# Split weights halved over two steps, and table scatters spread evenly, in the first expert layer

## The chip, the cores and the metric

The kernel runs as one program on one core of a Trainium2 chip. The metric is the device time of one execution in microseconds (us); lower is better. TensorE (PE) does the matmuls, VectorE (DVE) and ScalarE (ACT) the elementwise work, GpSimd (POOL) the indirect DMAs, and SyncE (SP) issues the plain DMAs. Each engine runs its own instructions in the order in which they are written, and engines wait for each other by semaphores.

## The reference, cut to what matters

Four residual parts run one after the other on 4 x 1024 rows of 256 values: cross attention to 77 context rows, a mixture of 8 experts with two chosen per token, a 16-head cross attention, and a mixture of experts with fixed capacity. The change lies in the second part:

```python
scores = jnp.einsum('td,ed->te', xf, gate_w)
probs = jax.nn.softmax(scores, axis=-1)
weights, idx = jax.lax.top_k(probs, 2)
weights = weights / jnp.sum(weights, axis=-1, keepdims=True)
x1 = jax.nn.silu(jnp.einsum('td,efd->tef', xf, w1))
x3 = jnp.einsum('td,efd->tef', xf, w3)
out_all = jnp.einsum('tef,edf->ted', x1 * x3, w2)
expert_outs = jnp.take_along_axis(out_all, idx[:, :, None], axis=1)
result = jnp.einsum('tkd,tk->td', expert_outs, weights)
```

The third part multiplies by its own matrices (Wk, Wv, Wq, Wo) and by the context; these are loaded and split while the second part runs.

## The kernel before, in words

**Numbers as two halves.** An f32 operand of a matmul is carried as two f16 tiles: a high part (ACT: scaled and cast) and a low part (DVE: scaled value minus high part, one SCALAR_TENSOR_TENSOR). Three matmuls make a product (`mm3`, lines 124 to 126).

**The expert layer.** The tokens' choices are sorted into 39 blocks (`NB0`) of 256 rows, each of one expert. A table in DRAM (`tab`) holds, for each place in a block, the token and its weight. GpSimd writes it with indirect DMAs (`scatter_tile`, line 374: two per tile of 128 tokens). The first twelve blocks (`NBE`) need only the first five of eight groups of tokens; the last three groups are twelve tiles, numbered 0 to 11 here. Tiles 0 and 1 are scattered ahead of the block loop, the others inside it as `LATE_SCATTERS` says (line 960), at the place of `late_scatter` in the loop.

**The block loop.** Every engine runs `pipeline(...)`: at step s it does, in the order of its list, each piece of work for block s - lag. The first steps are written out, so that steps may differ. The lists are:

- SP: table of block s (`load_table`, lines 931 to 942), then a piece for block s - 2 (`load_piece`, 945 to 957).
- GpSimd: gather of block s (L970, two indirect DMAs of 128 rows), late scatters, add of block s - 3 (L980, two accumulating indirect DMAs).
- TensorE: first half of the up projections of block s - 2 (psG, psU), transposes of block s - 1 (psX), second half of block s - 2, down projection of block s - 3 (psY).
- ScalarE: silu of half 0 of block s - 2, high rows of block s - 1 (`bxh`, L1038), silu of half 1, results of block s - 3 (`yo`, L1052), high piece for block s - 1 (L1063).
- VectorE: hidden of half 0 of block s - 2 (three operations, L1079, L1082, L1084), low rows of block s - 1 (`bxl`, L1070), hidden of half 1, low piece for block s - 1 (L1095).

Where a step is numbered below, it is this s. At step s the first up projection on TensorE needs the low rows and the hidden values of half 0 that VectorE made at its step s - 1.

**The pieces.** Five operands of the next part are loaded and split beside blocks 10 to 14 (`FIRST_PIECE`, `PIECES`): ctx1 (231 KB), wk1 and wv1 (768 KB each, two regions), wq1 and wo1 (1 MB each, one region). So piece i is made high and low at step 11 + i, and its load stands in SP's list at step 12 + i. All five pass through one staging tile `raw1`. A piece is loaded into it once the low part of the piece before is done, which this line says, with b_w1l counting finished low parts:

```python
wait(sp, b_w1l, i)
```

ScalarE waits for the load ahead of the high part, VectorE for the high part ahead of the low part.

**The table's second part.** Before the table of block 12, SP waits until the list of late blocks is made and every scatter has landed. The pieces' loads come behind this wait:

```python
if isinstance(j, int) and j == NBE:
    sp.wait_ge(s_blk, EARLY_STEPS + LATE_STEPS)
    sp.wait_ge(s_sct[1], 16 * 2 * GT * (NG - GE))
```

Of the kernel before, what the change touches and what calls it, by code (L numbers as in the profile page):

```python
# [27 lines left out]
ALU = mybir.AluOpType  # L28
# [3 lines left out]
P = 128  # L32
# [27 lines left out]
NB0 = (2 * B * S + E * (BR - 1)) // BR  # L60
# [5 lines left out]
def wait(e, sem, value):  # L66

    if not isinstance(value, int) or value > 0:
        e.wait_ge(sem, value)
# [17 lines left out]
def pipeline(e, n, depth, work, unroll=2, straight=False):  # L87

    def step(j, phase):
        for lag, fn in work:
            item = j - lag
            if isinstance(item, int) and not 0 <= item < n:
                continue
            fn(item, (phase - lag) % unroll)

    first = depth + 1  # L100
    turns = (n - first) // unroll
    if turns < 2 or straight:
        turns = 0
    for j in range(min(first, n + depth - 1)):
        step(j, j % unroll)
    if turns:
        with e.Fori(0, turns) as u:
            for c in range(unroll):
                step(u * unroll + (first + c), (first + c) % unroll)
    for j in range(first + turns * unroll, n + depth - 1):  # L110
        step(j, j % unroll)
# [34 lines left out]
def program(nc, a, out, tab, n0_rows, x1_rows, n_rows):  # L146
    ctx = ExitStack()
    with ctx:
        def sb(name, shape, dt=F32, on=ctx, side=None):
            return on.enter_context(nc.sbuf_tensor(name, shape, dt, side=side))  # L150
# [505 lines left out]
        def attn0_vector(dve):  # L656
# [178 lines left out]
            def early_list(g, par):  # L835
                if g != GE - 1:
# [37 lines left out]
        HP = H // 2  # L874
# [9 lines left out]
        PIECES = [("ctx1", "ctxT", NKEY, SK), ("wk1", "wk1", H * DH, SW), ("wv1", "wv1", H * DH, SW),  # L884
                  ("wq1", "wqT1", D, SW), ("wo1", "wo1", D, SW)]
        tiles_of = {"ctx1": 2, "wk1": 2, "wv1": 2, "wq1": HP, "wo1": HP}
        split1 = {name: [sb(f"{name}{part}", [P, tiles_of[name] * cols], F16, r2, "right") for part in "hl"]
                  for name, _, cols, _ in PIECES}
        r3 = ExitStack()
        raw1 = sb("raw1", [P, HP * D], F32, r3, "right")  # L890
        r3.close()
        e0.close()

        def regions(i):

            name, _, cols, _ = PIECES[i]
            n = tiles_of[name]
            return [(P, 0, n * cols)] if n == HP else [(P, 0, cols), (DC - P, cols, 2 * cols)]
# [21 lines left out]
        b_w1h = sem("b_w1h")  # L920
        b_w1l = sem("b_w1l")

        FIRST_PIECE = 10
        PEEL = FIRST_PIECE + len(PIECES)

        def piece_of(j):
            i = j - FIRST_PIECE if isinstance(j, int) else -1
            return i if 0 <= i < len(PIECES) else None

        def ffn0_sync(sp):  # L930
            def load_table(j, par):
# [3 lines that stand above are left out]
                    for n in range(2):  # L935
                        sp.wait_ge(s_n0[n], 16 * (NG // 2))
                    sp.dma_start(gts1[:], a["gate1"]).then_inc(b_w1, 16)
                    sp.dma_start(bo[:], a["bo1"]).then_inc(b_w1, 16)
                if not isinstance(j, int) or j >= 2:
                    sp.wait_ge(b_tab[par], 16 * (j // 2))  # L940
                row = sp.value_load(blkrow[0:1, bass.ds(j, 1)], min_val=0, max_val=E * REG)
                sp.dma_start(tabs[:, bass.ds(j, 1), :, :].rearrange("p j n c -> p (j n) c"),
                             tab[bass.ds(row, BR), :].rearrange("(n p) c -> p n c", p=P)).then_inc(b_tab[par], 16)

            def load_piece(j, par):
                i = piece_of(j)
                if i is None:
                    return
                name, src, cols, _ = PIECES[i]
                wait(sp, b_w1l, i)  # L950
                for rows, c0_, c1_ in regions(i):
                    if tiles_of[name] == HP:
                        sp.dma_start(raw1[:].rearrange("p (k d) -> p k d", d=D), a[src].rearrange("(k p) d -> p k d", p=P))\
                          .then_inc(b_w1, 16)
                    else:
                        sp.dma_start(raw1[0:rows, c0_:c1_], a[src][(c0_ // cols) * P:(c0_ // cols) * P + rows, :])\
                          .then_inc(b_w1, 16)
            pipeline(sp, NB0, PEEL + 1, [(0, load_table), (2, load_piece)])

        LATE_SCATTERS = {1: (2,), 2: (3, 4), 3: (5,), 4: (6,), 5: (7,), 6: (8,), 7: (9,), 8: (10,), 9: (11,)}  # L960

        def ffn0_gpsimd(pool):
            def gather(j, ph):
# [19 lines left out]
            def late_scatter(j, ph):  # L983
                for n in LATE_SCATTERS.get(j, ()):
                    g, k = GE + n // GT, n % GT
# [81 lines left out]
        def ffn0_vector(dve):  # L1067
            def rows_low(j, par):
                dve.wait_ge(b_xh, j + 1)
                dve.scalar_tensor_tensor(bxl[:, par, :, :], psX[par][:, :, :], SX, bxh[:, par, :, :],  # L1070
                                         ALU.mult, ALU.subtract).then_inc(b_xl, 1)

            def hidden(half):
                def run(j, par):
                    if half == 0:
                        wait(dve, b_y, j - 1)
                    f = slice(half * HF, (half + 1) * HF)
                    dve.wait_ge(b_sil[half], j + 1)
                    dve.scalar_tensor_tensor(hid[:, half, :, :], psU[half][:, :, :], SH / (SX * SW), sil[:, half, :, :],  # L1079
                                             ALU.mult, ALU.mult).then_inc(b_hid[half], 1)  # L1080
                    dve.wait_ge(b_hid[half], 2 * j + 1)
                    dve.tensor_copy(hh[:, par, f, :], hid[:, half, :, :]).then_inc(b_hid[half], 1)  # L1082
                    dve.wait_ge(b_hid[half], 2 * j + 2)
                    dve.tensor_tensor(hl[:, par, f, :], hid[:, half, :, :], hh[:, par, f, :], ALU.subtract)\  # L1084
                       .then_inc(b_hl[half], 1)
                return run

            def low_piece(j, par):
                i = piece_of(j)
                if i is None:  # L1090
                    return
                name, _, _, scale = PIECES[i]
                dve.wait_ge(b_w1h, i + 1)
                for rows, c0_, c1_ in regions(i):
                    ins = dve.scalar_tensor_tensor(split1[name][1][0:rows, c0_:c1_], raw1[0:rows, c0_:c1_], scale,  # L1095
                                                   split1[name][0][0:rows, c0_:c1_], ALU.mult, ALU.subtract)
                ins.then_inc(b_w1l, 1)
            late = Chain(dve, s_blk, EARLY_STEPS, 1)
            late.steps = LATE_STEPS
            cols = slice(NBE, NB0)  # L1100
            done = done_of(NB0 - NBE)

            def late_list(j, par):
                if not isinstance(j, int):
                    return
                if j == 0:
                    dve.wait_ge(s_row, 4 * NG - 2)
                    late(dve.tensor_scalar(most[:, 1:E + 1], cum[:], float(NBE), None, ALU.min))
                    late(dve.tensor_tensor(taken[:, 0:E], most[:, 1:E + 1], most[:, 0:E], ALU.subtract))
                    late(dve.tensor_tensor(cnt[:], base[:], reg8[:], ALU.subtract))  # L1110
                    block_counts(dve, late)
                if j == 1:
                    experts_of(dve, late, done, start, cols)
                    late(dve.scalar_tensor_tensor(mj[:, cols], iotaj[:, 0:NB0 - NBE], taken[:, 0:1], mj[:, cols], ALU.add, ALU.subtract))
                    late(dve.tensor_scalar(lt[:, cols], ej[:, cols], float(E), float(BR), ALU.is_lt, ALU.mult))
                    late(dve.tensor_tensor(mj[:, cols], mj[:, cols], lt[:, cols], ALU.mult))
                    place_blocks(dve, late, cols)
                    late.end()
            pipeline(dve, NB0, PEEL, [(2, hidden(0)), (1, rows_low), (2, hidden(1)), (1, low_piece), (2, late_list)])

        l0.close()

# [125 lines left out]
        def prep_tensor(pe):  # L1248
            cth, ctl = split1["ctx1"]
            pe.wait_ge(b_w1h, len(PIECES))  # L1250
            pe.wait_ge(b_w1l, len(PIECES))
            for turn, (name, psum) in enumerate((("wk1", psM), ("wv1", psN))):
                wh, wl = split1[name]
                for m in range(HP):
# [1144 lines left out]
```

## Time and profile before

| | |
|---|---|
| median of 3 runs | 1408.33 us (1406.64 to 1409.36) |
| profiled execution | 1407.95 us |
| its span | 1406.2 us |
| PE busy | 1297.4 us (92%) |
| DVE busy | 911.0 us (65%) |
| ACT busy | 761.5 us (54%) |
| POOL busy | 627.0 us (45%) |

The span is the time from the first to the last instruction; 1.75 us of the profiled execution lie around it. Times in the trace count from the start of the span. The block loop of the first expert layer takes the stretch from about 161 us to 510 us. Busy shares are averages over all four parts, so what a step costs is read from the stretch in which it stands: which wait ends last there. Operations of DVE and ACT overlap by up to 0.1 us at their ends.

### The profile page before, as it was taken

The numbers are of one execution on the slowest core, as the hardware profiler recorded it, in microseconds if no ns is written. First come the engines' busy times: TensorE is split into PE (matmuls) and PEld (weight loads), VectorE is DVE, ScalarE is ACT, GpSimd is POOL, SyncE is SP. The second block draws the span as 40 slices with busy tenths as digits, with TensorE's granted clock in tenths as the row PEclk, the third lists the DMA queues.
The fourth block names the chain that finished last, engine by engine and source line by source line (L and its number), as shares of the span: only waits on it lengthen the run. The fifth ranks groups of instructions, "written<-read, shape, count | busy, mean of one in ns | idle before, by whom it ended". The sixth has DMA issues, their size and how long they took to land.

```text
span 1406.2 us, 29217 instructions
## 1 busy us (share of the span) xinstructions
PE 1297.4 (92%) x9858; PEld 975.7 (69%) x9859; DVE 911.0 (65%) x2128; ACT 761.5 (54%) x2315; POOL 627.0 (45%) x664
## 2 busy tenths in 40 slices
PE   7966699999999999899999985899999999999997
PEld 3755588879999968788888773356656666566555
DVE  2887664565555577778776885777776555566651
ACT  3775332432332365988887752655645555555551
POOL 2177678666666540454444433133333333333113
PEclk8675599999999999999999996999999999999999
DMA  4657444654334351100210103244444444444322
GB/s 146 213 163 184 96 50 56 122 109 67 63 60 64 63 142 40 39 32 32 91 39 24 34 31 93 106 120 121 121 121 124 150 158 148 126 130 129 108 45 31
DMA packets 81546, 133.17 MB, mean 95 GB/s; under 512 B 24662, under 2 KB 71260, under 8 KB 76316
## 3 DMA queue, kind: packets, MB, share of 16 engines
q1 hardware_dynamic: 51132, 93.92, 20.1%
q0 software_dynamic: 29312, 37.57, 16.5%
q8 instruction: 61, 1.00, 0.3%
q14 instruction: 49, 0.40, 0.1%
q10 hardware_dynamic: 992, 0.27, 0.1%
HBM read 95.08 MB, written 36.65 MB: 94 GB/s over the span
## 4 chain that ended last, share of the span: by engine, by line
PE 70%; DVE 10%; DMA 6%; issue 5%; POOL 5%; ACT 2%; SPq 0%; POOLq 0%; ACTq 0%; DVEq 0%
PE psG L124 5%; PE psG L126 5%; PE psG L125 5%; PE psU L124 5%; PE psU L126 5%; PE psU L125 5%; PE psYb L124 4%; PE psYb L125 4%; PE psYb L126 4%; DMA stage<-in_w 3%; PE psP L1798 2%; PE psS L124 2%; PE psS L125 2%; PE psS L126 2%; PE psOL L126 2%
## 5 line engine op out<-in xcount | busy, mean ns | idle before, releaser
L2118 POOL DMA_INDIRECT out_x<-yo,gidx x64 | 100.2, 1566 | 324.0 <-ACT yo L2220 310.8
L2268 DVE SCALAR_TENSOR_TENSOR hid<-psU,sil 128x512 f32<-128x512 f32 x128 | 88.4, 691 | 167.2 <-ACT sil L2209 166.7
L980 POOL DMA_INDIRECT x_rows<-yo,tabs x78 | 124.7, 1599 | 91.7 <-ACT yo L1052 68.0
L1720 ACT ACTIVATE pr<-psS,mx 128x77 f32<-128x77 f32 x512 | 158.8, 359 | 5.2 <-DVE mx L1889 5.2
L2209 ACT ACTIVATE sil<-psG 128x512 f32<-128x512 f32 x128 | 76.4, 597 | 118.1 <-PE psU L126 118.1
L126 PE MATMUL psYb<-W1dh,hl 128*128 128x256 f16 x512 | 139.6, 273 | 0.0
L125 PE MATMUL psYb<-W1dl,hh 128*128 128x256 f16 x512 | 139.6, 273 | 0.0
L124 PE MATMUL psYb<-W1dh,hh 128*128 128x256 f16 x512 | 139.6, 273 | 0.0
L1079 DVE SCALAR_TENSOR_TENSOR hid<-psU,sil 128x512 f32<-128x512 f32 x78 | 53.8, 690 | 127.3 <-ACT sil L1043 127.2
L1720 ACT ACTIVATION_READ_ACCUMULATOR pr<-psS,mx 128x1 f32 x512 | 123.6, 242 | 0.0
L1043 ACT ACTIVATE sil<-psG 128x512 f32<-128x512 f32 x78 | 46.5, 596 | 134.2 <-PE psU L126 132.2
L970 POOL DMA_INDIRECT bx<-n_rows,tabs x78 | 84.6, 1084 | 26.0 <-issue 22.6
L1651 POOL TENSOR_SCALAR rs<-mv 128x1 f32<-128x1 f32 x64 | 14.2, 222 | 180.8 <-DVE mv L1849 180.7
L2103 POOL DMA_INDIRECT gx<-n_rows,gidx x64 | 68.4, 1068 | 47.4 <-DVE gxl L2261 23.6
L124 PE MATMUL psG<-bxh,Wh 128*128 128x256 f16 x312 | 85.7, 275 | 3.9 <-DVE bxl L1070 3.9
L2220 ACT ACTIVATE yo<-psYb,gsc 128x256 f32<-128x256 f32 x64 | 26.8, 470 | 115.1 <-PE psYb L126 115.1
L124 PE MATMUL psOL<-N,pt 128*128 128x256 f16 x320 | 87.3, 273 | 0.7 <-DVE pt L1872 0.7
L125 PE MATMUL psOL<-N,pt 128*128 128x256 f16 x320 | 87.2, 273 | 0.0
L126 PE MATMUL psOL<-N,pt 128*128 128x256 f16 x320 | 87.2, 273 | 0.0
L2281 DVE TENSOR_TENSOR hl<-hid,hh 128x512 f16<-128x512 f32 x128 | 87.2, 681 | 0.0
L125 PE MATMUL psG<-bxl,Wh 128*128 128x256 f16 x312 | 85.7, 275 | 0.0
L126 PE MATMUL psG<-bxh,Wl 128*128 128x256 f16 x312 | 85.7, 275 | 0.0
(407 smaller groups left out, 4331.1 us busy)
## 6 DMA issues: line engine op xcount, KB each, us to landing
w1u<-in_w SPq DMA_DIRECT2D x16, 2048.0 KB, 7.4
w1d<-in_w SPq DMA_DIRECT2D x16, 1024.0 KB, 9.7
stage<-in_w SPq DMA_DIRECT2D x8, 1536.0 KB, 8.9
X<-in_x SPq DMA_DIRECT2D x8, 512.0 KB, 8.6
n_rows<-xc SPq DMA_DIRECT2D x8, 512.0 KB, 9.0
x_rows<-X SPq DMA_DIRECT2D x8, 512.0 KB, 10.2
X<-x_rows SPq DMA_DIRECT2D x8, 512.0 KB, 8.0
out_x<-X SPq DMA_DIRECT2D x32, 128.0 KB, 1.7
```

Source lines behind the costliest of these rows:

```text
L124: pe.matmul(o, lh, rh, start=first, stop=False)
L125: pe.matmul(o, lh, rl, start=False, stop=False)
L126: return pe.matmul(o, ll, rh, start=False, stop=stop)
L970: pool.indirect_dma_start(bx[:, par, n, :], None, n0_rows[:, :], bass.IndirectOffsetOnAxis(tabs[:, j, n, 0:1], 0)).then_inc(b_in[par], 16)
L980: pool.indirect_dma_start(x1_rows[:, :], bass.IndirectOffsetOnAxis(tabs[:, j, n, 0:1], 0), yo[:, par, n, :], None, compute_op=ALU.add).the ...
L1079: dve.scalar_tensor_tensor(hid[:, half, :, :], psU[half][:, :, :], SH / (SX * SW), sil[:, half, :, :], ALU.mult, ALU.mult).then_inc(b_hid[ ...
L1720: ins = act.activation(pr1[:, par, h * LK:(h + 1) * LK], psS1[:, q, i * LK:(i + 1) * LK], ACT.Exp, bias=mx1[:, h:h + 1], scale=1.0 / (SX * ...
L2103: pool.indirect_dma_start(gx[:, j % 2, n, :], None, n_rows[0:2 * S * (j // E + 1), :], bass.IndirectOffsetOnAxis(gidx[:, half, col:col + 1 ...
L2118: pool.indirect_dma_start(out_rows[:, :], bass.IndirectOffsetOnAxis(gidx[:, half, col:col + 1], 0), yo1[:, j % 2, n, :], None, compute_op= ...
L2209: act.activation(sil1[:, f % 2, :], psG1[f % 2][:], ACT.Silu, scale=1.0 / (SX * SW)).then_inc(d_sil, 1)
L2268: dve.scalar_tensor_tensor(hid1[:, f % 2, :], psU1[f % 2][:], SH / (SX * SW), sil1[:, f % 2, :], ALU.mult, ALU.mult).then_inc(d_hid, 1)
L2281: dve.tensor_tensor(hl1[:, par, f, :], hid1[:, f % 2, :], hh1[:, par, f, :], ALU.subtract).then_inc(d_hl, 1)
```

## The change

Two edits. The low part of a piece becomes two operations of one half each: `low_piece(0)` stands where the whole one stood, and `low_piece(1)` one step later (lag 2), behind the low rows and ahead of the second half's hidden values. Each half counts one on b_w1l, so the counts waited for are doubled. `parts` names the two halves: the two regions where a piece has two, otherwise two halves of the columns. The table's late scatters, which were one tile at steps 1 and 3 to 9 and two tiles at step 2, become one tile at each of the steps 1 to 10; tiles 4 to 11 go one step later.

```diff
+        def parts(i):
+
+            name, _, cols, _ = PIECES[i]
+            n = tiles_of[name]
+            return [(P, 0, n * cols // 2), (P, n * cols // 2, n * cols)] if n == HP else regions(i)
+
...
-                wait(sp, b_w1l, i)
+                wait(sp, b_w1l, 2 * i)
...
-        LATE_SCATTERS = {1: (2,), 2: (3, 4), 3: (5,), 4: (6,), 5: (7,), 6: (8,), 7: (9,), 8: (10,), 9: (11,)}
+        LATE_SCATTERS = {n - 1: (n,) for n in range(2, 12)}
...
-            def low_piece(j, par):
-                i = piece_of(j)
-                if i is None:
-                    return
-                name, _, _, scale = PIECES[i]
-                dve.wait_ge(b_w1h, i + 1)
-                for rows, c0_, c1_ in regions(i):
-                    ins = dve.scalar_tensor_tensor(split1[name][1][0:rows, c0_:c1_], raw1[0:rows, c0_:c1_], scale,
-                                                   split1[name][0][0:rows, c0_:c1_], ALU.mult, ALU.subtract)
-                ins.then_inc(b_w1l, 1)
+            def low_piece(n):
+                def run(j, par):
+                    i = piece_of(j)
+                    if i is None:
+                        return
+                    name, _, _, scale = PIECES[i]
+                    dve.wait_ge(b_w1h, i + 1)
+                    rows, c0_, c1_ = parts(i)[n]
+                    dve.scalar_tensor_tensor(split1[name][1][0:rows, c0_:c1_], raw1[0:rows, c0_:c1_], scale,
+                                             split1[name][0][0:rows, c0_:c1_], ALU.mult, ALU.subtract).then_inc(b_w1l, 1)
+                return run
...
-            pipeline(dve, NB0, PEEL, [(2, hidden(0)), (1, rows_low), (2, hidden(1)), (1, low_piece), (2, late_list)])
+            pipeline(dve, NB0, PEEL + 1, [(2, hidden(0)), (1, rows_low), (2, low_piece(1)), (2, hidden(1)), (1, low_piece(0)), (2, late_list)])
...
-            pe.wait_ge(b_w1l, len(PIECES))
+            pe.wait_ge(b_w1l, 2 * len(PIECES))
```

## Rows read from the trace of the kernel before

**Rows 1.** Profile page, part 4: the chain that ended last, shares by engine.

```profile
PE 70%; DVE 10%; DMA 6%; issue 5%; POOL 5%; ACT 2%; SPq 0%; POOLq 0%; ACTq 0%; DVEq 0%
```

**Rows 2.** Stretches from one TensorE step to the next: length, busy us, granted clock, DMA.

```profile
262.70:270.99 8.29, 8.29 (x78) 7.47 (x76) 5.49 (x8) 4.30 (x7) 5.49 (x4) 1.00 0.49 85
270.99:281.35 10.36, 8.68 (x78) 7.33 (x76) 6.17 (x10) 5.06 (x9) 6.19 (x4) 1.00 0.66 141
281.35:291.40 10.05, 8.69 (x76) 7.34 (x77) 6.35 (x9) 3.96 (x6) 6.89 (x4) 1.00 0.66 164
291.40:301.77 10.37, 8.69 (x77) 7.36 (x77) 6.36 (x9) 4.86 (x8) 6.84 (x4) 1.00 0.65 135
...
301.77:343.26 41.49, 41.49 (x381) 37.41 (x381) 23.45 (x38) 11.83 (x23) 26.05 (x20) 1.00 0.45 61
```

**Rows 3.** Chain of waits, 240 to 345 us: start, length, what it was.

```profile
268.41 5.79 DMA raw<-in_wv
...
288.78 6.08 DMA raw<-in_wo
```

**Rows 4.** ScalarE's timeline: start, length, instruction, idle time before it and releaser.

```profile
255.33 0.80 ACT L1063 ACTIVATE ctx1h<-raw 128x308 f16<-128x308 f32 x2
...
274.21 2.00 ACT L1063 ACTIVATE wv1h<-raw 128x1024 f16<-128x1024 f32 x2 [2.18 <-DMA raw<-in_wv]
```

**Rows 5.** VectorE's timeline, the pieces' low parts and what follows the last.

```profile
256.16 0.86 DVE L1095 SCALAR_TENSOR_TENSOR ctx1l<-raw,ctx1h 128x308 f16<-128x308 f32 x2 [1.67 <-ACT ctx1h L1063]
257.92 0.69 DVE L1079 SCALAR_TENSOR_TENSOR hid<-psU,sil 128x512 f32<-128x512 f32 x1 [0.90 <-ACT sil L1043]
...
265.65 2.35 DVE L1095 SCALAR_TENSOR_TENSOR wk1l<-raw,wk1h 128x1024 f16<-128x1024 f32 x2 [2.73 <-ACT wk1h L1063]
...
276.25 2.35 DVE L1095 SCALAR_TENSOR_TENSOR wv1l<-raw,wv1h 128x1024 f16<-128x1024 f32 x2 [4.05 <-ACT wv1h L1063]
...
286.46 2.29 DVE L1095 SCALAR_TENSOR_TENSOR wq1l<-raw,wq1h 128x2048 f16<-128x2048 f32 x1 [3.56 <-ACT wq1h L1063]
...
296.83 2.29 DVE L1095 SCALAR_TENSOR_TENSOR wo1l<-raw,wo1h 128x2048 f16<-128x2048 f32 x1 [3.87 <-ACT wo1h L1063]
299.04 0.68 DVE L1079 SCALAR_TENSOR_TENSOR hid<-psU,sil 128x512 f32<-128x512 f32 x1
...
300.85 0.68 DVE L1070 SCALAR_TENSOR_TENSOR bxl<-psX,bxh 128x512 f16<-128x512 f32 x1
```

**Rows 6.** GpSimd's timeline: first add, tile 11's first scatter, gather of block 10.

```profile
185.65 1.61 POOL L980 DMA_INDIRECT x_rows<-yo,tabs  x1 [3.87 <-ACT yo L1052]
...
237.94 1.02 POOL L374 DMA_INDIRECT tab<-tokw,slots  x1 [0.30 <-issue]
...
245.71 0.98 POOL L970 DMA_INDIRECT bx<-n_rows,tabs  x1 [0.30 <-issue]
```

**Rows 7.** SP's waits, 240 to 310 us: total us, times, longest.

```profile
SPq L936 <- DMA tab<-tokw,slots: 64.5, 1, 64.5
```

**Rows 8.** SP's timeline of issues: start, length, DMA.

```profile
247.08 1.01 SPq L956 DMA_DIRECT2D raw<-in_ctxT  x2
...
257.05 0.85 SPq L956 DMA_DIRECT2D raw<-in_wk  x2
...
268.03 0.85 SPq L956 DMA_DIRECT2D raw<-in_wv  x2
```

**Rows 9.** DMA issues, 140 to 350 us: out<-in, engine, count, us to landing.

```profile
bx<-n_rows,tabs POOLq DMA_INDIRECT x46, 2.9
```

**Rows 10.** Stretches of the first part and of the loop's start, columns as rows 2.

```profile
115.60:120.50 4.90, 0.05 (x2) 0.01 (x1) 2.17 (x11) 4.21 (x4) 3.67 (x5) 0.69 0.76 151
120.50:124.00 3.50, 3.50 (x35) 2.70 (x36) 3.43 (x16) 2.28 (x5) 1.79 (x2) 0.50 0.48 32
...
165.00:170.00 5.00, 3.18 (x14) 2.20 (x15) 1.68 (x8) 1.88 (x2) 3.94 (x4) 0.50 0.30 56
170.00:175.00 5.00, 5.00 (x39) 4.13 (x37) 1.54 (x3) 1.08 (x2) 3.87 (x4) 0.79 0.45 59
```

## The prediction

> **What bounds the kernel now.** I read the profile's page first, and its chain that ended last: 70% of the span lies on TensorE [rows 1]. So the question for any edit is whether it stretches or shortens the time from one TensorE step to the next. The change touches two places of the block loop, and I looked at each.
>
> The stretches between TensorE steps come second [rows 2]. A step without pieces takes 8.29 us and TensorE is busy throughout. The three steps that start at 270.99, 281.35 and 291.40 take 10.36, 10.05 and 10.37 us, with 8.7 us busy in each. From 301.77 on TensorE is busy without a gap again. So the pieces cost 30.78 - 3 x 8.29 = 5.9 us in all now, and a shift of the step at 301.77 (step 17) is not taken up later in the loop.
>
> What stretches those steps stands in the chain of waits: the loads into `raw1` themselves [rows 3]. One piece's low part ends, its load is issued at once (wk's low part begins at 265.65 and takes 2.35; wv's load is issued at 268.03), the load takes some 6 us, ScalarE stands idle for it (2.18 us for wv), makes the high part, VectorE makes the low part, and the next load goes out [rows 3, 4, 5, 8]. This is a closed circle through one staging tile. From low part to low part it takes 10.60, 10.21 and 10.37 us [rows 5], which is what TensorE's steps show. TensorE, the silus and the hidden values only follow it.
>
> Ahead of the pieces GpSimd sets the pace, and SP waits 64.5 us in one place, for the last scatter [rows 7]. The load of ctx1, the first piece, comes behind that wait; it is issued at 247.08, and 8.25 us pass until ScalarE makes the high part, so at present it has time to spare [rows 4, 8].
>
> **The scatters.** The count stays; one tile (two scatters) leaves step 2 and one comes into step 10. At step 2 nothing is won: before the first add GpSimd stands idle for 3.87 us until ScalarE has the results of block 0 [rows 6], and without two scatters (1.02 and 0.30 of idle time each, 2.6 us) it stands idle for 6.5 instead. From that add on GpSimd's order for steps 3 to 9 is the same, tile for tile.
>
> Tile 11 goes from 237.94 to behind the gather of block 10, which ends at 245.71 + 0.98; with the usual 0.30 it starts at 246.99 [rows 6]. That is 9.05 us later, and SP's wait ends as much later, since SP waits for nothing else there. On GpSimd's own queue the two scatters push back the add of block 7 and the gather of block 11 by up to 2.6 us, and TensorE's transposes of that block by no more; I cost this at nothing, since TensorE waits longer than that for the pieces in the next steps (below). Without that cover it costs up to 2.6 us.
>
> The load of ctx1 is issued at 247.08 + 9.05 = 256.13 instead [rows 8]. How long it takes is not seen, for ScalarE came to it late. One of 128 KB took 2.9 us [rows 9]; wv's, three times as large, 274.21 - 268.03 = 6.18 [rows 4, 8]. I take 3.5 us (231 KB in two issues half a microsecond apart, nearer to the first) and keep 2.9 and 6.2. So it lands at 259.6, behind ScalarE's old time of 255.33, and the low part can start 0.83 later, at 260.5, where it started at 256.16: 4.3 us late [rows 4, 5].
>
> **The low parts.** The work on VectorE stays: two halves of wv take 2.35 us where one operation of wq of the same size takes 2.29 [rows 5], so 0.06 us a piece. What changes is when `raw1` comes free. The first half stands where the whole one stood. The second half is behind the next step's hidden values of half 0 and its low rows. After wo these take 300.85 - 299.04 = 1.81 us and 0.68 us [rows 5], together 2.5 us. The next load waits for the second half, so the circle grows by 2.5 us, to about 12.9: half, hidden, low rows, half, load, high part. Nothing in it can go ahead. ScalarE's silu for those hidden values is done while VectorE makes the first half, and TensorE made their sums a step before; ScalarE's next high part waits for the load anyway, as it does now. A wait comes onto no other engine's queue; SP's tables for blocks 14 to 17 are behind the later loads, but SP issues them about two steps ahead of GpSimd's gathers, so nobody comes to wait for them.
>
> **The sum.** ctx: first half 260.5 to 260.9, hidden and low rows to 263.4, second half 0.47, so wk's load goes out at 263.9 instead of 257.05 [rows 8]. With wv's time from issue to low part, 276.25 - 268.03 = 8.22, wk's first half starts at 272.1 instead of 265.65: 6.5 us late. Three turns of the circle follow (wk to wv, wv to wq, wq to wo), 2.5 us each: 7.5, so wo's first half starts 14.0 us late. The last piece then gives back a half, as only 1.15 of its 2.29 us stand ahead of the hidden values: 14.0 - 1.15 = 12.85. The low rows behind them start TensorE's step 17, which goes from 301.77 to about 314.6, and from there TensorE's gapless pace carries the shift to the end. The profiled execution of 1407.95 us becomes 1420.8. It lies 0.4 us below the median of the runs shown, 1408.33, which makes 1421.2; I forecast 1421.0. With the ends for ctx1's load the term is 12.2 to 15.5, so 1420.5 to 1423.8.
>
> One cost the trace shows only elsewhere. In each of the four slow steps TensorE now gets an idle stretch of about 12.9 - 8.3 = 4.6 us. In the first part, a stretch of 4.90 us in which TensorE did almost nothing has a mean granted clock of 0.69, and in the next 3.50 us, all busy, it is 0.50: the lower level, 1.2 GHz [rows 10]. At the loop's start the lower level holds over 3.18 us of busy time, and the next 5 us have a mean of 0.79, so some 2.1 us of them are at the lower level; 5.3 us at half speed lose 2.6 us [rows 10]. In three of the four steps the idle time would absorb that; only behind the last does it reach the end. A fall costs from nothing to 8.3 us (a whole step at half speed, as none of the busy 3.50 us got more). I take nothing, for a step that has been slowed leaves half the idle time for the next to fall in.
>
> The Trainium skill, "TensorE: Matmul & The Clock Gate", section "HAM oscillation — how this bites in real kernels", speaks against the change here: a TensorE that waits for a transfer in each turn of a loop falls back to the lower clock and starts every burst cold. The stretch with 0.69 agrees with it; the shorter gaps beside the pieces now, with clock 1.00, are no test of it. By the rule each of the four bursts would start slow, and the sum would be that of the third rival.
>
> **The rivals.**
> 1. *Only the halves count* (1418). If SP's wait ended early enough, ctx1 would be ready as now. Then its halves delay wk's load by hidden and low rows alone, from 257.05 to 260.9; wk's first half is at 269.1, 3.5 late; 3.5 + 7.5 - 1.15 = 9.8 us. It needs GpSimd to reach tile 11 some 5 us sooner. Against it: its order from 185.65 on is unchanged [rows 6].
> 2. *Faster* (1404). VectorE's whole low part stands ahead of the hidden values by which TensorE's step starts; if that burst were the price, each of four pieces would give back a half, 4 x 1.15 = 4.6 us, up to the 5.9 that the pieces cost. It decides if the load is in before ScalarE asks for it, with the second half's 2.5 us taken off: wv's load would have to land 4.7 us sooner than it does, which leaves it 1.5 us for 768 KB [rows 4, 8]. Nothing in the profile speaks for that.
> 3. *The clock falls and the last burst is cold* (1424). The main sum plus 2.6. Were every whole step at half speed, 16.6 us against 12.9 of the circle, 3 x 3.7 + 8.3 would come on top: 1440; I leave that out as the loop's matmuls did get the clock back [rows 10].
> 4. *No change*. The shift would have to end in an idle stretch of TensorE's behind step 17 of some 12 us; the rows show none up to 343 us [rows 2].
>
> **How the numbers follow.** Main sum 0.68, first rival 0.10, third 0.12, second 0.05, fourth 0.05. A difference of 0.2% (2.8 us) is about what a measurement of this kernel can tell from none. So slower 0.90, same 0.05, faster 0.05. The range goes from 1414, below the first rival, to 1427, above the third with the late end of ctx1's load; it leaves out the two rivals on the other side and the far clock. The likeliest case's own range is 1419 to 1425.
>
> **What would show it.** Right: VectorE's second halves behind the low rows, with SP's issue of the next load right after each; low part to low part near 12.9 us; SP's long wait 9 us longer; TensorE's steps 14 to 16 near 13 us, and a step 17 about 13 us later. Wrong: a load issued ahead of the second half, ScalarE no longer idle for `raw1`, or a step 17 that starts before 301.77. The size is off if ctx1 lands elsewhere than 259.6, or if the clock in the stretch behind step 17's start is under 1.00.

## The result, and the profile after

The changed kernel takes 1426.14 us (median of 4 runs, 1421.64 to 1429.52) where the kernel before takes 1408.84 (4 runs): a ratio of 1.012, 95% interval 1.0101 to 1.0138, so 14 to 19 us slower. The forecast was 1421.0 with a range of 1414 to 1427.

The profiled execution of the changed kernel is its slowest, 1429.52 us, 21.6 more than the one before. Of these, 3.35 us lie ahead of the block loop, in code that both kernels share: the first gather starts at 160.87 in the one and at 164.22 in the other, and in the runs below it starts anywhere from 158.5 to 164.6. From the first gather to the last the loop takes 321.8 us before and 339.5 after. These 17.7 us are the change, and what follows counts from each kernel's first gather where two traces are compared. First and last gather before, then in the changed kernel:

```profile
160.87 1.37 POOL L970 DMA_INDIRECT bx<-n_rows,tabs  x1 [2.50 <-DMA tabs<-tab]
...
482.70 1.09 POOL L970 DMA_INDIRECT bx<-n_rows,tabs  x1 [0.30 <-issue]
```

```profile
164.22 1.28 POOL L976 DMA_INDIRECT bx<-n_rows,tabs  x1 [2.60 <-DMA tabs<-tab]
...
503.71 1.09 POOL L976 DMA_INDIRECT bx<-n_rows,tabs  x1 [0.30 <-issue]
```

TensorE's steps 14 to 17 of the changed kernel, and the time behind them, columns as in rows 2:

```profile
278.78:292.75 13.97, 8.47 (x76) 7.39 (x77) 6.70 (x10) 4.17 (x7) 5.68 (x5) 0.92 0.44 94
292.75:307.30 14.55, 10.74 (x77) 8.54 (x77) 6.70 (x10) 4.10 (x6) 5.65 (x5) 0.84 0.44 108
307.30:321.11 13.81, 10.13 (x76) 8.25 (x77) 6.70 (x10) 4.10 (x6) 5.65 (x5) 0.88 0.51 115
321.11:331.10 9.99, 9.99 (x77) 8.30 (x78) 7.06 (x11) 1.68 (x3) 4.24 (x4) 0.83 0.43 54
331.10:347.70 16.60, 16.60 (x155) 14.96 (x153) 8.91 (x15) 5.08 (x10) 10.40 (x8) 1.00 0.49 57
```

The three slow steps of [rows 2], 10.05 to 10.37 us, are now 13.81 to 14.55. VectorE's timeline shows why: from wk on each second half stands 3.5 us behind the first, behind hidden values and low rows. For wk1 both halves are shown, for the other pieces the first.

```profile
263.68 0.48 DVE L1102 SCALAR_TENSOR_TENSOR ctx1l<-raw,ctx1h 128x308 f16<-128x308 f32 x1 [5.84 <-ACT ctx1h L1069]
...
274.93 1.23 DVE L1102 SCALAR_TENSOR_TENSOR wk1l<-raw,wk1h 128x1024 f16<-128x1024 f32 x1 [6.05 <-ACT wk1h L1069]
276.07 0.68 DVE L1085 SCALAR_TENSOR_TENSOR hid<-psU,sil 128x512 f32<-128x512 f32 x1
...
277.86 0.68 DVE L1076 SCALAR_TENSOR_TENSOR bxl<-psX,bxh 128x512 f16<-128x512 f32 x1
278.46 1.21 DVE L1102 SCALAR_TENSOR_TENSOR wk1l<-raw,wk1h 64x1024 f16<-64x1024 f32 x1
...
288.91 1.23 DVE L1102 SCALAR_TENSOR_TENSOR wv1l<-raw,wv1h 128x1024 f16<-128x1024 f32 x1 [7.14 <-ACT wv1h L1069]
...
303.45 1.23 DVE L1102 SCALAR_TENSOR_TENSOR wq1l<-raw,wq1h 128x1024 f16<-128x1024 f32 x1 [7.72 <-ACT wq1h L1069]
...
317.26 1.23 DVE L1102 SCALAR_TENSOR_TENSOR wo1l<-raw,wo1h 128x1024 f16<-128x1024 f32 x1 [6.97 <-ACT wo1h L1069]
```

SP's issues of the loads follow at the end of each second half:

```profile
259.67 1.01 SPq L962 DMA_DIRECT2D raw<-in_ctxT  x2
...
267.12 0.86 SPq L962 DMA_DIRECT2D raw<-in_wk  x2
...
279.70 0.88 SPq L962 DMA_DIRECT2D raw<-in_wv  x2
...
293.67 0.37 SPq L959 DMA_DIRECT2D raw<-in_wqT  x1
...
308.22 0.37 SPq L959 DMA_DIRECT2D raw<-in_wo  x1
```

And ScalarE's high parts wait for them, where [rows 4] had 2.18 us for wv and no wait for ctx1:

```profile
262.84 0.81 ACT L1069 ACTIVATE ctx1h<-raw 128x308 f16<-128x308 f32 x2 [4.07 <-DMA raw<-in_ctxT]
...
286.87 2.00 ACT L1069 ACTIVATE wv1h<-raw 128x1024 f16<-128x1024 f32 x2 [9.81 <-DMA raw<-in_wv]
...
301.51 1.91 ACT L1069 ACTIVATE wq1h<-raw 128x2048 f16<-128x2048 f32 x1 [10.47 <-DMA raw<-in_wqT]
...
315.32 1.91 ACT L1069 ACTIVATE wo1h<-raw 128x2048 f16<-128x2048 f32 x1 [9.71 <-DMA raw<-in_wo]
```

From issue to high part the loads of wv, wq and wo take 7.17, 7.84 and 7.10 us. Before it was 6.18, then 284.52 - 278.63 = 5.89 and 294.88 - 288.78 = 6.10. SP's long wait is 9.5 us longer than in [rows 7]:

```profile
SPq L942 <- DMA tab<-tokw,slots: 74.0, 1, 74.0
```

GpSimd's timeline gives what stands beside the long loads. Tile 11's scatter is at 250.23, 86.0 us behind the first gather where it was 77.1 [rows 6]. The first add of each pair starts 2.35 us ahead of a load (277.34 and 279.70, 291.32 and 293.67, 305.88 and 308.22), the second with the load:

```profile
250.23 1.02 POOL L374 DMA_INDIRECT tab<-tokw,slots  x1 [0.30 <-issue]
...
277.34 2.09 POOL L986 DMA_INDIRECT x_rows<-yo,tabs  x1 [3.23 <-ACT yo L1058]
279.73 1.58 POOL L986 DMA_INDIRECT x_rows<-yo,tabs  x1 [0.30 <-issue]
...
291.32 2.08 POOL L986 DMA_INDIRECT x_rows<-yo,tabs  x1 [7.38 <-ACT yo L1058]
293.70 1.57 POOL L986 DMA_INDIRECT x_rows<-yo,tabs  x1 [0.30 <-issue]
...
305.88 2.06 POOL L986 DMA_INDIRECT x_rows<-yo,tabs  x1 [7.98 <-ACT yo L1058]
308.25 1.58 POOL L986 DMA_INDIRECT x_rows<-yo,tabs  x1 [0.30 <-issue]
```

This is no chance: once ScalarE stands at the high part until the load is in, the high part's end releases both VectorE's chain to the next load and ScalarE's results, which release the adds.

### The profile page after: what moved, and what is told of

Read it like the earlier page. It is cut to its first block, busy times and chain, and to the rows that moved or that the text cites. A ratio compares the mean times of both kernels' runs of the same rounds, so it can differ in the third digit from the quotient of the medians.

```text
span 1427.7 us, 29219 instructions
## 1 busy us (share of the span) xinstructions
PE 1295.2 (91%) x9858; PEld 972.1 (68%) x9859; DVE 912.1 (64%) x2130; ACT 760.8 (53%) x2315; POOL 623.0 (44%) x664
## 4 chain that ended last, share of the span: by engine, by line
PE 68%; DVE 11%; DMA 8%; issue 5%; POOL 5%; ACT 2%; SPq 1%; POOLq 0%; ACTq 0%; DVEq 0%
PE psG L124 5%; PE psG L125 5%; PE psG L126 5%; PE psU L125 5%; PE psU L124 5%; PE psU L126 5%; PE psYb L124 4%; PE psYb L125 4%; PE psYb L126 4%; DMA stage<-in_w 3%; PE psP L1805 2%; PE psS L124 2%; PE psS L125 2%; PE psOL L125 2%; PE psOL L126 2%
## 5 line engine op out<-in xcount | busy, mean ns | idle before, releaser
L976 POOL DMA_INDIRECT bx<-n_rows,tabs x78 | 80.3, 1030 | 26.4 <-issue 22.5
```

What stands on the lines that cost most here:

```text
L976: pool.indirect_dma_start(bx[:, par, n, :], None, n0_rows[:, :], bass.IndirectOffsetOnAxis(tabs[:, j, n, 0:1], 0)).then_inc(b_in[par], 16)
```

## The experiments

All ratios are to runs of the kernel before on the same chip; the interval is 95%.

**1. The scatters alone.** The kernel before with the new `LATE_SCATTERS`.

> Only the table's scatters go one tile a step; the low parts are as before. Theory (staging circle: load, high part, low part through one tile): SP's wait ends 9 us later, ctx1's low part starts 4.3 us late, wk's load goes out at about 261.3 instead of 257.05 and its high part starts 3.8 us late; the circle itself keeps its 10.2 to 10.6 us, so TensorE's step 17 comes 3.9 us later: 1408.8 + 3.9 = 1412.7. Rival (the moved scatters lie in idle time of GpSimd and nothing else hangs on them): 1408.8.

Measured: 1412.6 us, ratio 1.002 (1.001 to 1.0029), so 1.4 to 4.1 us slower: the scatters' move costs, and by the way that was named, since ScalarE now waits for ctx1 and then for wk. The expected 3.9 us is inside the interval, near its upper end. In the profile the turns are a little shorter than before (269.34 to 279.31 on VectorE, 9.97 us), as the loads take 5.5 to 5.9 us there.

```profile
259.69 0.81 ACT L1063 ACTIVATE ctx1h<-raw 128x308 f16<-128x308 f32 x2 [3.93 <-DMA raw<-in_ctxT]
267.30 2.01 ACT L1063 ACTIVATE wk1h<-raw 128x1024 f16<-128x1024 f32 x2 [2.34 <-DMA raw<-in_wk]
```

**2. The halves alone.** The changed kernel with the old `LATE_SCATTERS`.

> Only the low parts are halved, the second half a step later behind hidden and low rows; scatters as before. Theory (staging circle): 9.8 us by the circle's growth of 2.5 us a turn, and if the loads last 7 to 7.8 us instead of 6 as in the changed kernel, 4 more, and 1.7 if the clock falls before step 17: 1418.6 to 1424.3. Rival (VectorE's burst ahead of the hidden values is the price): 4.6 us faster, 1404.2.

Measured: 1419.93 us, ratio 1.0073 (1.0058 to 1.0088), 8 to 12 us slower and inside what was expected, near its lower end. It is near the first rival's price in the prediction, 9.8 us, and the opposite of the second rival's. The first halves, and step 17:

```profile
270.39 1.22 DVE L1102 SCALAR_TENSOR_TENSOR wk1l<-raw,wk1h 128x1024 f16<-128x1024 f32 x1 [5.33 <-ACT wk1h L1069]
...
282.36 1.23 DVE L1102 SCALAR_TENSOR_TENSOR wv1l<-raw,wv1h 128x1024 f16<-128x1024 f32 x1 [5.41 <-ACT wv1h L1069]
...
296.37 1.22 DVE L1102 SCALAR_TENSOR_TENSOR wq1l<-raw,wq1h 128x1024 f16<-128x1024 f32 x1 [7.19 <-ACT wq1h L1069]
...
309.41 1.22 DVE L1102 SCALAR_TENSOR_TENSOR wo1l<-raw,wo1h 128x1024 f16<-128x1024 f32 x1 [6.19 <-ACT wo1h L1069]
```

```profile
313.26:323.23 9.97, 9.97 (x77) 8.32 (x78) 7.04 (x11) 1.68 (x3) 4.23 (x4) 0.83 0.46 54
```

The three turns grow by 7.84 us in all (the prediction had 7.5), and step 17 comes 9.07 us late; the clock behind it costs 1.67 us more (9.97 us of work instead of 8.30). So the nearness to 9.8 is in part luck, as that price had no term for the clock. The loads of wv, wq and wo take 5.13, 7.31 and 6.32 us, 18.8 in all and hardly more than the 18.2 before. wv's is short although two full adds run beside it, which start 0.5 and 2.4 us behind the load here:

```profile
275.19 0.85 SPq L962 DMA_DIRECT2D raw<-in_wv  x2
```

```profile
275.72 1.61 POOL L986 DMA_INDIRECT x_rows<-yo,tabs  x1 [3.25 <-ACT yo L1058]
277.63 1.58 POOL L986 DMA_INDIRECT x_rows<-yo,tabs  x1 [0.30 <-issue]
```

Runs 1 and 2 cost 3.0 and 10.3 us by the medians, 13.3 together, where the change costs 17.3. The other 4 us come only with both edits; the three loads are 3.35 us longer in the changed kernel than here.

**3. The second half ahead of the hidden values.** As run 2, with

```diff
-[(2, hidden(0)), (1, rows_low), (2, low_piece(1)), (2, hidden(1)), (1, low_piece(0)), (2, late_list)]
+[(2, low_piece(1)), (2, hidden(0)), (1, rows_low), (2, hidden(1)), (1, low_piece(0)), (2, late_list)]
```

> As the run with the halves only, but the second half stands first in VectorE's step, ahead of the hidden values, so nothing is between the two halves. Theory (staging circle): the circle is 10.2 to 10.6 us again, loads of about 6 us, 1408.8 to 1409.5. Rival (two operations, a second count on the semaphore and one more written-out step cost by themselves): 1413 or more.

Measured: 1408.3 us, ratio 0.9992 (0.9982 to 1.0002): no difference. Two operations, two counts and one more written-out step cost nothing. What costs in run 2 is only what was put between the halves.

**4. Thin adds.** The changed kernel; the adds of blocks 10 to 12 write 16 of 128 rows each and leave out the rest.

```diff
+                rows = 16 if j in (10, 11, 12) else P
                 for n in range(NB):
-                    pool.indirect_dma_start(x1_rows[:, :], bass.IndirectOffsetOnAxis(tabs[:, j, n, 0:1], 0),
-                                            yo[:, par, n, :], None, compute_op=ALU.add).then_inc(b_out[par], 16)
+                    pool.indirect_dma_start(x1_rows[:, :], bass.IndirectOffsetOnAxis(tabs[0:rows, j, n, 0:1], 0),
+                                            yo[0:rows, par, n, :], None, compute_op=ALU.add).then_inc(b_out[par], 16)
```

> The changed kernel, but the adds of blocks 10, 11 and 12 write only 16 of 128 rows each (the other rows' results of these blocks are left out). Theory (the loads of wv, wq and wo last 7.1 to 7.8 us because the two adds issued 2.35 us ahead of each share the DMA engines with them): these loads take 5.1 to 6.2 us, the circle 12 to 13 us instead of 13.8 to 14.5, 4 us faster than the changed kernel: about 1422. Rival (the loads are long for another reason): loads as long as before, 1426.

Measured: 1420.46 us, ratio 1.0085 (1.0068 to 1.0102), where the changed kernel has 1.012. The first halves on VectorE:

```profile
271.61 1.22 DVE L1103 SCALAR_TENSOR_TENSOR wk1l<-raw,wk1h 128x1024 f16<-128x1024 f32 x1 [5.87 <-ACT wk1h L1070]
...
283.50 1.22 DVE L1103 SCALAR_TENSOR_TENSOR wv1l<-raw,wv1h 128x1024 f16<-128x1024 f32 x1 [5.35 <-ACT wv1h L1070]
...
295.87 1.23 DVE L1103 SCALAR_TENSOR_TENSOR wq1l<-raw,wq1h 128x1024 f16<-128x1024 f32 x1 [5.85 <-ACT wq1h L1070]
...
308.32 1.23 DVE L1103 SCALAR_TENSOR_TENSOR wo1l<-raw,wo1h 128x1024 f16<-128x1024 f32 x1 [5.91 <-ACT wo1h L1070]
```

Turns of 11.89, 12.37 and 12.45 us, against 13.98, 14.54 and 13.81 in the changed kernel; the three loads take 5.08, 5.67 and 5.74 us, 5.6 less in all, and the medians differ by 5.7. The first adds still start 2.0 to 2.4 us ahead of the loads, with fewer bytes. So the adds' traffic is what made the loads long. (The times say less than the loads do: the intervals of the two ratios just touch, at 1.0102 and 1.0101.)

**5. Pieces two blocks later.** The changed kernel with `FIRST_PIECE = 12`.

> The changed kernel, but the pieces start two blocks later (FIRST_PIECE 12). Theory (the moved scatters cost only by the late load of ctx1): ctx1 is there before ScalarE asks for it, no wait for it, and only the halves' cost is left, as in the run with the halves only: 1420. Rival (the scatter at step 10 costs by GpSimd's queue): still 1426.

Measured: 1419.71 us, ratio 1.0083 (1.0065 to 1.0101): as run 2, whose scatters are the old ones. ScalarE comes to ctx1 without a wait:

```profile
269.34 0.80 ACT L1069 ACTIVATE ctx1h<-raw 128x308 f16<-128x308 f32 x2
```

So the moved scatters cost through ctx1's load, not through GpSimd's queue. The six runs go from 1414.34 to 1424.51, and the profile is of the fastest. In it the loads of wv, wq and wo take 4.87, 6.62 and 6.45 us, 17.9 in all: with ctx1 in time they are short again, as in run 2, and two adds begin 0.4 and 2.4 us behind wv's load. This fits a cost of the late ctx1 in two ways, by its own lateness and by where wv's load then falls among the adds.

**6. A piece at every other block.** The kernel before, with two of TensorE's steps for a turn of the circle.

```diff
-        PEEL = FIRST_PIECE + len(PIECES)
+        PEEL = FIRST_PIECE + 2 * len(PIECES)
...
-            return i if 0 <= i < len(PIECES) else None
+            return i // 2 if 0 <= i < 2 * len(PIECES) and i % 2 == 0 else None
```

> The kernel before, but piece i stands at block 10 + 2i instead of 10 + i, so that each turn of the staging circle has two TensorE steps (16.6 us) for its 10.4 us. Theory (staging circle): the 5.9 us that the pieces cost the kernel before go, ScalarE no longer waits for raw1, TensorE's steps with pieces take 8.3 us: 1402.9. Rival (the pieces cost what they do by ScalarE's and VectorE's own work in the step): as before, 1408.8.

Measured: 1410.22 us, ratio 0.9999 (0.9987 to 1.0011): nothing gained, a miss. The circle is off the path as the theory has it, for ScalarE no longer waits for `raw1`. But the time was given back in TensorE's waits for gathers, from 255 to 345 us:

```profile
PE psX L999 <- DMA bx<-n_rows,tabs: 4.2, 3, 1.5
```

The kernel before has such waits there too, but in steps that the circle stretches anyway:

```profile
PE psX L999 <- DMA bx<-n_rows,tabs: 2.5, 3, 1.0
```

GpSimd issues the second gather of block 14 at 281.32 for 0.98 us, and TensorE's transposes start at 286.66, 4.4 us behind its end; with no load issued ahead of it, this takes about 2 us (the gather of block 10 before, [rows 6], ends at 246.69, and its transposes start at 248.67). The load of wv had gone out at 279.40, just ahead of that block's two gathers (280.01 and 281.32). That the load is the reason is tested in run 8.

**7. Both edits, a piece at every other block.**

> Both edits of the change, with piece i at block 10 + 2i. Theory (staging circle): with two steps for a turn the halves cost nothing, and ctx1's lateness of 4 us is taken up by the spare step: as the kernel before with pieces at every other block, 1410, at most 1 us more. Rival (halves or moved scatters cost by themselves): 1413 or more.

Measured: 1414.05 us, ratio 1.0038 (1.0023 to 1.0053), 3 us over what was expected and where the rival had it: a second miss. The waits for gathers are larger here, though the profile is of the fastest run, 1408.96 us:

```profile
PE psX L1005 <- DMA bx<-n_rows,tabs: 7.0, 4, 2.6
```

**8. The load behind the gather.** Run 6, and in `load_piece`, behind the wait for the low part:

```diff
+                if i:
+                    sp.wait_ge(b_in[j % 2], 16 * NB * (j // 2 + 1))
```

> The kernel before with pieces at every other block, and each load of a piece but the first waits on SP until the gather of the block at which it stands has landed. Theory (in the run with every other block the gain was given back because a piece's load is issued 0.6 to 3 us ahead of a gather, which then takes 4 us instead of 2 to land, and TensorE's transposes wait 1.3 to 1.5 us three times): these three waits, 4.2 us, go: 1405.5. Rival (GpSimd's queue, whose second add is stretched to 2.4 to 3.4 us by VectorE's low part, makes the gathers late): no gain, 1410.

Measured: 1404.23 us, ratio 0.9969 (0.9955 to 0.9984). This is faster than both kernels, by 2.3 to 6.3 us. TensorE waits for nothing from 255 to 345 us, and the loop from first to last gather takes 478.3 - 162.5 = 315.8 us, 6.0 less than before.

**9. Run 7 with the load behind the gather.**

> Both edits of the change, pieces at every other block, and each load of a piece but the first waits on SP until the gather of the block at which it stands has landed. Theory (with two steps for a turn the halves and the moved scatters cost nothing; the 4 to 5 us that the run with both edits at every other block lost are gathers behind a piece's load, TensorE waits 1.1 to 2.6 us three times): these waits go, 1404 to 1405.5, as the run without the edits. Rival (halves or moved scatters cost by themselves): 1407 or more.

Measured: 1404.9 us, ratio 0.9978 (0.9965 to 0.9992), with one wait for a gather left:

```profile
PE psX L1007 <- DMA bx<-n_rows,tabs: 0.8, 1, 0.8
```

With the circle off the path and the loads out of the gathers' way, the two edits together cost nothing that these runs can tell, and bring nothing. It also settles run 7: what it lost was the gathers behind the loads, not the halves themselves.

## Why the prediction was right, and where its sizes were off

**The cause was right.** One staging tile, a closed circle, and a second half that frees the tile only behind hidden values and low rows: the timeline shows that order, run 2 prices it, run 3 takes it away with everything else of the split left in, and runs 8 and 9 show that it costs nothing where the circle has time.

**The scatters were right.** Nothing was won at step 2 (the idle time ahead of the first add went from 3.87 to 6.04 us). Tile 11 came 8.9 us later, counted from the first gather (9.05 forecast), ctx1's load took 3.17 us (3.5 taken), its low part started 4.17 us late (4.3), wk's first half 5.93 us late (6.5). Runs 1 and 5 show that the scatters cost by way of ctx1's load. What the sum lacked is that with both edits the later loads are longer too (next paragraph).

**The circle's growth was too small.** "The circle grows by 2.5 us" priced the three turns at 7.5. They grew from 31.2 to 42.3 us, by 11.15. The order put between the halves gave what was said: the second half starts 3.53 us behind the first (274.93 to 278.46), of which 1.1 is the first half itself. The rest is the loads: 22.1 us for the three, against 18.2 before. I took their durations from before, though the two edits together moved all three loads to where the adds go out, and run 4 shows that the adds are the reason. With the split alone the turns grew by 7.84 and the 7.5 would have been right (run 2). The term that was too small is thus the circle's growth, and the step that failed is "Nothing in it can go ahead", which asked what could shorten the circle and not what now runs beside its transfer. What sets the size stays open: with a first add about as far ahead, wq's load took 7.84 us in the changed kernel, 7.31 in run 2 and 6.62 in run 5.

**The clock.** "I take nothing" was wrong. Three of the four bursts began at the lower level, 1.2 GHz: the steps at 292.75, 307.30 and 321.11 were busy for 10.74, 10.13 and 9.99 us instead of 8.3, behind idle stretches of 5.51, 3.81 and 3.68 us; the one at 278.78, behind 3.37 us, was not slowed (in run 2 one behind 3.35 us was, with 10.13 us of work). As expected, the first two were hidden in the circle and the last reached the end: 9.99 - 8.30 = 1.69 us. The reason I gave, that a slowed step leaves too little idle time for the next to fall in, did not hold, since the longer loads left more of it. Where the loads were shorter it did hold: in runs 4 and 5 a slowed step (10.14 and 11.09 us of work) left 2.24 and 2.08 us idle, and the next burst ran at 2.4 GHz (in run 4 the last one was slow again, behind 3.98 us):

```profile
299.72:312.17 12.45, 8.47 (x77) 7.40 (x77) 6.40 (x10) 4.10 (x6) 5.36 (x5) 1.00 0.41 109
```

```profile
324.12:332.42 8.30, 8.30 (x76) 7.45 (x77) 6.75 (x11) 1.68 (x3) 4.55 (x4) 1.00 0.47 65
```

The rule of the Trainium skill, "TensorE: Matmul & The Clock Gate", section "HAM oscillation — how this bites in real kernels", was the better guide: it held for three of the four bursts, though its cost came in only once.

**The sum.** wo's first half is 17.08 us late, counted from the first gather (14.0 forecast). Less the half that is given back, step 17 is 15.99 us late (12.85 forecast). With 1.69 for the clock that makes 17.7, which is the loop's difference, and 17.3 is that of the medians. The forecast was thus 5 us short and its likeliest case's own range, 1419 to 1425, was missed. That 1426.14 is inside the whole range, by 0.9 us, is in part luck: the room at its upper end was made for the clock and a late ctx1, but ctx1 landed no later than forecast, and longer loads, for which no term stood, took its place. The prediction's own sign of a wrong size, a clock under 1.00 behind step 17's start, came true (0.83).

**Rivals.** The first (only the halves) is refuted for the change as a whole by run 1, and its price is about what run 2 shows. The second (faster) is refuted by run 2: a shorter burst ahead of the hidden values gives back 1.09 us once, at the last piece, while the circle sets the steps before. The third was a part of the truth with 1.69 us instead of 2.6. The fourth fell: TensorE waits for nothing behind step 17 to the end of the loop in both traces.

## What to carry to other kernels

Where an operation is cut in two and moved, ask first whose release hangs on its last part: a buffer that is freed later can cost more than the burst that was spread. Look for a closed circle of load, use and release through a single buffer, and compare its length with the step; giving it two steps is worth something only if its transfers do not then run in front of others that the bound engine waits for. A transfer's duration taken from the trace of before holds only as long as what runs beside it, and what is issued just ahead of it, stays the same.

## What the runs showed of the hardware

A load issued on SP and indirect DMAs issued on GpSimd slow each other by amounts that matter. The load of wv (768 KB in two DMAs) took 5.08 us from issue to use with thin adds beside it (run 4), 6.18 in the kernel before, and 7.17 in the changed kernel, where the first of two full adds starts 2.35 us ahead of it and the second with it; with both full adds behind it (0.5 and 2.4 us) it took 5.13 (run 2). wq's megabyte took 5.67 with thin adds, 5.89 before and 7.84 in the changed kernel. The other way round, a gather behind wv's load took 4.4 us from the end of its issue to TensorE's start instead of about 2 (run 6).
